# Decoder layer on eight cores: mask copies earlier in the level loop, one of them on ScalarE, the diagonal added to y, the gate product later

## What was changed

`MASKED` falls from 5 to 4. Level 4's scores are copied by ScalarE in four pieces of 16 partitions, behind the two tanh of the gate. VectorE does each level's masked copy before the other work of that level, and G's add, r u k and V's mixing each move one or more levels later. The masked copy of the diagonal into `at` (128x512) is gone; instead VectorE forms y from PSUM as v * dsum + at*v, in place of ScalarE's two copies of y. On TensorE the products between the levels are reordered; the diagonal's products move behind level 6, and the second gate product (Wg2, two products of 256 columns) moves from behind level 6 to behind the cross product of y. The conversions `high` are split differently on ScalarE.

```diff
-MASKED = 5
+MASKED = 4
@@ ScalarE
-            high(WHOLE, 9)
+            high(WHOLE, 7)
             act.wait_ge(g1_pe, 1)
             a.activation(g1a[:], bank[7][:, 0:S], ACT.Tanh)
             a.activation(g1b[:], bank[7][:, S:2 * S], ACT.Tanh).then_inc(g1_done, 1)
-            high(9, 10)
-            act.wait_ge(ds_pe, 1)
-            a.activation(dsum[:], bank[4][:, 0:NK * NH].rearrange("p (k n) -> p k n", k=NK), ACT.Copy).then_inc(ds_done, 1)
-            high(10, 12)
+            flat_at = at[:].rearrange("p k n t -> p (k n) t")
+            act.wait_ge(at_dve, MASKED)
+            for k in range(NK):
+                act.wait_ge(lv[k], 5)
+            h = 1 << MASKED
+            for o in range(0, P, 2 * h):
+                last = a.activation(flat_at[o:o + h, :, o + h:o + 2 * h], scores(MASKED)[o:o + h, :, o // 2:o // 2 + h], ACT.Copy)
+            last.then_inc(at_16, 1)
...
             a.activation(flat_at[0:HD, :, HD:P], scores(6)[0:HD], ACT.Copy).then_inc(at_act, 1)
+            act.wait_ge(lv_last, 1)
+            a.activation(at2[:], bank[0][:, 0:S].rearrange("p (n t) -> p n t", n=NH), ACT.Copy).then_inc(at_act, 1)
+            act.wait_ge(ds_pe, 1)
+            a.activation(dsum[:], bank[6][:, 0:NK * NH].rearrange("p (k n) -> p k n", k=NK), ACT.Copy).then_inc(ds_done, 1)
             act.wait_ge(g_pe, 1)
             a.activation(gg[:], bank[7][:, 0:S], ACT.Copy).then_inc(g_done, 1)
-            act.wait_ge(lv_last, 1)
-            a.activation(at2[:], bank[0][:, 0:S].rearrange("p (n t) -> p n t", n=NH), ACT.Copy).then_inc(at_act, 1)
-
-            for k in range(NK):
-                act.wait_ge(y_pe, k + 1)
-                a.activation(y[:, k], bank[Y[k]][:, 0:C], ACT.Copy).then_inc(y_done, 1)
+            high(7, 10)
...
-            high(12, 14)
+            high(10, 13)
...
-            high(14, EX)
+            high(13, EX)
@@ VectorE, level loop (behind the scaling of rp)
-                if j == 0:
-                    add_own(G_)
-                    own_products()
-                elif j == 1:
-                    mix_in(V_)
                 if j < MASKED:
...
                     v.copy_predicated(dst, msk, src).then_inc(at_dve, 1)
-                if j == MASKED:
-
-                    dve.wait_ge(ds_done, 1)
-                    dve.wait_ge(at_dve, MASKED)
-                    v.copy_predicated(at[:].rearrange("p k n t -> p (k n) t"),
-                                      ident.bitcast(I32).unsqueeze(1).to_broadcast([P, NK * NH, P]),
-                                      bc(dsum[:].rearrange("p k n -> p (k n)"), [P, NK * NH, P])).then_inc(at_dve, 1)
+                if j == 1:
+                    add_own(G_)
+                elif j == 2:
+                    own_products()
+                elif j == 3:
+                    mix_in(V_)
@@ VectorE
             def head_moments(k):
-                dve.wait_ge(y_done, k + 1)
+                dve.wait_ge(ds_done, 1)
+                dve.wait_ge(y_pe, k + 1)
                 for n in range(NH):
+                    v.scalar_tensor_tensor(y[:, k, head(n)], vv[:, k, head(n)], dsum[:, k, n:n + 1], bank[Y[k]][:, head(n)],
+                                           ALU.mult, ALU.add).then_inc(y_done, 1)
+                for n in range(NH):
+                    dve.wait_ge(y_done, k * NH + n + 1)
                     v.bn_stats(gst[:, k * NH + n, :], y[:, k, head(n)]).then_inc(gn_st, 1)
@@ TensorE
+            V = bank[5][:, S:2 * S]
...
-                if j >= 2:
+                if j == MASKED + 2:
+                    pe.wait_ge(at_16, 1)
+                elif j >= 2:
                     pe.wait_ge(at_dve, j - 1)
...
             level(1)
-            pe.wait_ge(x5_dve, 1)
-            t.matmul(bank[7][:, 0:S], W["Wg1"][:, 0:P], x5[:, G_], start=True, stop=True)
+            pe.wait_ge(wv_step, 3)
+            for k in range(NK):
+                t.matmul(V[:, tile(k)], xT[:, 1 + k * P:1 + (k + 1) * P], WvTc[:], start=k == 0, stop=False)
             level(2)
             pe.wait_ge(wq_step, 3)
             t.matmul(bank[6][:, 0:C], W["wk"], wqc[:], start=True, stop=True).then_inc(mq_pe, 1)
+            level(3)
+            pe.wait_ge(x5_dve, 1)
+            t.matmul(bank[7][:, 0:S], W["Wg1"][:, 0:P], x5[:, G_], start=True, stop=True)
+            level(4)
             t.matmul(bank[7][:, S:2 * S], W["Wg1"][:, GR - P:GR], x5[:, G_], start=True, stop=True).then_inc(g1_pe, 1)
-            level(3)
-
-            pe.wait_ge(ruk_done, 1)
-            for k in range(NK):
-                last = t.matmul(bank[4][:, k * NH:(k + 1) * NH], ruk[:, tile(k)], W["hsel"], start=True, stop=True)
-            last.then_inc(ds_pe, 1)
-            level(4)
-
-            pe.wait_ge(wv_step, 3)
+            level(5)
             pe.wait_ge(mixed_done, NS)
             for k in range(NK):
-                t.matmul(bank[5][:, tile(k)], xT[:, 1 + k * P:1 + (k + 1) * P], WvTc[:], start=k == 0, stop=False)
-            level(5)
-            for k in range(NK):
-                last = t.matmul(bank[5][:, tile(k)], mixed[:, V_, tile(k)], WvTc[:], start=False, stop=k == NK - 1)
+                last = t.matmul(V[:, tile(k)], mixed[:, V_, tile(k)], WvTc[:], start=False, stop=k == NK - 1)
             last.then_inc(v_pe, 1)
             level(6)
-            pe.wait_ge(g1_done, 1)
-            t.matmul(bank[7][:, 0:S], W["Wg2a"], g1a[:], start=True, stop=False)
-            t.matmul(bank[7][:, 0:S], W["Wg2b"], g1b[:], start=False, stop=True).then_inc(g_pe, 1)
+            pe.wait_ge(mq_done, 1)
+            pe.wait_ge(ruk_done, 1)
+            for k in range(NK):
+                last = t.matmul(bank[6][:, k * NH:(k + 1) * NH], ruk[:, tile(k)], W["hsel"], start=True, stop=True)
+            last.then_inc(ds_pe, 1)
...
                 last = t.matmul(bank[Y[1]][:, head(n)], at2[:, n, :], vv[:, 0, head(n)], start=False, stop=n == NH - 1)
             last.then_inc(y_pe, 1)
-
-
+            pe.wait_ge(g1_done, 1)
+            t.matmul(bank[7][:, 0:S], W["Wg2a"], g1a[:], start=True, stop=False)
+            t.matmul(bank[7][:, 0:S], W["Wg2b"], g1b[:], start=False, stop=True).then_inc(g_pe, 1)
 
             def yT(k):
-                pe.wait_ge(y_done, k + 1)
+                pe.wait_ge(y_done, (k + 1) * NH)
```

More of the change, by code:

```diff
@@ L230, in decoder_layer @@
         kq_up = [sem(f"kq_up{k}") for k in range(NK)]
-        tot_up, at_dve, at_act = sem("tot_up"), sem("at_dve"), sem("at_act")
+        tot_up, at_dve, at_16, at_act = sem("tot_up"), sem("at_dve"), sem("at_16"), sem("at_act")
         lv_last, y_pe, y_done = sem("lv_last"), sem("y_pe"), sem("y_done")
@@ L440, in _ @@
             a.activation(g1b[:], bank[7][:, S:2 * S], ACT.Tanh).then_inc(g1_done, 1)
-            high(9, 10)
-            act.wait_ge(ds_pe, 1)
-            a.activation(dsum[:], bank[4][:, 0:NK * NH].rearrange("p (k n) -> p k n", k=NK), ACT.Copy).then_inc(ds_done, 1)
-            high(10, 12)
+            flat_at = at[:].rearrange("p k n t -> p (k n) t")
[6 more added lines that the diff above has]
+            last.then_inc(at_16, 1)
             act.wait_ge(v_pe, 1)
-            a.activation(vv[:], bank[5][:, 0:S].rearrange("p (k n) -> p k n", k=NK), ACT.Copy).then_inc(v_done, 1)
+            a.activation(vv[:], bank[5][:, S:2 * S].rearrange("p (k n) -> p k n", k=NK), ACT.Copy).then_inc(v_done, 1)
             for k in range(NK):
                 act.wait_ge(lv[k], 6)
-            act.wait_ge(at_dve, MASKED + 1)
-            flat_at = at[:].rearrange("p k n t -> p (k n) t")
             for o in (0, 2 * LR):
@@ L973, in keys @@
                 pe.wait_ge(d_ctx, 16)
+                pe.wait_ge(ds_done, 1)
                 c = slice(part * S, (part + 1) * S)
@@ L977, in _ @@
             level(0)
+            pe.wait_ge(h_done, 3)
             miu(V_)
             level(1)
-            pe.wait_ge(x5_dve, 1)
-            t.matmul(bank[7][:, 0:S], W["Wg1"][:, 0:P], x5[:, G_], start=True, stop=True)
+            pe.wait_ge(wv_step, 3)
+            for k in range(NK):
+                t.matmul(V[:, tile(k)], xT[:, 1 + k * P:1 + (k + 1) * P], WvTc[:], start=k == 0, stop=False)
             level(2)
@@ L984, in _ @@
             t.matmul(bank[6][:, 0:C], W["wk"], wqc[:], start=True, stop=True).then_inc(mq_pe, 1)
+            level(3)
+            pe.wait_ge(x5_dve, 1)
+            t.matmul(bank[7][:, 0:S], W["Wg1"][:, 0:P], x5[:, G_], start=True, stop=True)
+            level(4)
             t.matmul(bank[7][:, S:2 * S], W["Wg1"][:, GR - P:GR], x5[:, G_], start=True, stop=True).then_inc(g1_pe, 1)
-            level(3)
+            level(5)
+            pe.wait_ge(mixed_done, NS)
+            for k in range(NK):
+                last = t.matmul(V[:, tile(k)], mixed[:, V_, tile(k)], WvTc[:], start=False, stop=k == NK - 1)
+            last.then_inc(v_pe, 1)
+            level(6)
+            pe.wait_ge(mq_done, 1)
             pe.wait_ge(ruk_done, 1)
             for k in range(NK):
```

(15 more changed lines are left out.)

## The computation

```python
def wkv6(r, k, v, w, u):          # per core 2 sequences of T=128, 2 heads of 64
    dT = exp(w)
    def step(S, (rt, kt, vt, dt)):
        kv = vt[..., :, None] * kt[..., None, :]
        yt = einsum('bnj,bnij->bni', rt, S + uu[..., None, :] * kv)
        S = S * dt[..., None, :] + kv
        return S, yt
...
w = td_miu + tanh(w_in @ tdA) @ tdB
k = k_in @ Wk.T * exp(minimum(w, 0))
v = v_in @ Wv.T
r = r_in @ Wr.T
g = tanh(g_in @ Wg1) @ Wg2
y = wkv6(r, k, v, w, u)
yn = (y - mean(y)) / sqrt(var(y) + eps) * gamma + beta     # mean, var per head
x = x + (yn * g) @ Wo.T
...
x = x + cross_attention(layernorm(x), ctx)
x = x + mixture_of_experts(layernorm(x))
```

## Where the time went without the edit

| what | value |
|---|---|
| time, median of 3 runs | 65.53 us (65.46 to 65.7) |
| the profiled execution, its time | 66.16 us |
| span of its slowest core (core 1) | 64.4 us, the other cores 62.5 to 63.7 |
| TensorE / VectorE / ScalarE / GpSimd busy | 90% / 72% / 54% / 41% |
| chain that ended last | TensorE 78%, DMA 9%, VectorE 6%, issue 2% |
| chain between 18.8 and 33 us | TensorE alone, but for pieces of up to 0.07 us |
| copy of g out of PSUM (ScalarE, line 459) | 25.25 us, 0.38 us long |
| last matmul of y (line 1024) | ends at 26.98 us |
| first transpose of x1 (line 1057) | 29.50 us |

### One profiled run, no edit

The page is one execution under the profiler, slowest core; times in us unless marked ns, Lnnn a source line. Parts: engine busy times, 40 slices in busy tenths (PEclk is TensorE's granted clock), DMA queues, the critical chain, the costliest instruction groups (busy, mean ns, idle before and its releaser), DMA issues.

```text
span 64.4 us, 1307 instructions; the slowest of 8 cores (62.5 to 64.4 us)
## 1 busy us (share of the span) xinstructions
PE 57.7 (90%) x393; PEld 47.5 (74%) x393; DVE 46.1 (72%) x177; ACT 34.9 (54%) x106; POOL 26.5 (41%) x54
## 2 busy tenths in 40 slices
PE   4993399999969999999999997999999999999940
PEld 1330289876647877886479955999999999999930
DVE  4272795368899896599785475499999994958960
ACT  5200149998507998524996901289224938584200
POOL 6234130001836859089604842000000999986000
PEclk9999999999999999999999999999999999999999
DMA  0897899999998200000000000000000000000002
GB/s 0 215 181 227 260 344 290 302 283 321 332 344 329 84 0 5 0 0 0 0 5 0 0 0 10 0 0 0 0 0 0 0 0 15 0 0 0 0 0 81
DMA packets 2023, 5.84 MB, mean 91 GB/s; under 512 B 224, under 2 KB 608, under 8 KB 2016
## 3 DMA queue, kind: packets, MB, share of 16 engines
q1 hardware_dynamic: 2016, 5.76, 29.9%
HBM read 5.63 MB, written 0.13 MB: 89 GB/s over the span
## 4 chain that ended last, share of the span: by engine, by line
PE 78%; DMA 9%; DVE 6%; issue 2%; SPq 1%; ACT 0%; DVEq 0%
PE ps L1137 13%; DMA early<-in_early 9%; PE ps L969 6%; PE ps L1127 6%; PE ps L1126 6%; PE ps L1125 5%; PE ps L1094 5%; PE ps L900 3%; PE ps L1078 3%; PE ps L1086 3%; PE ps L1064 3%; PE ps L933 2%; PE ps L975 2%; PE ps L1052 1%; PE ps L1017 1%
## 5 line engine op out<-in xcount | busy, mean ns | idle before, releaser
L357 POOL TENSOR_TENSOR wl<-wffn,wh 128x256 fp32r<-128x256 f32 x15 | 10.5, 734 | 13.9 <-DVE r_tw L825 11.0
L1137 PE MATMUL ps<-wffn,aa 128*128 128x128 f32 x72 | 10.5, 276 | 0.0
L514 ACT ACTIVATE sg<-ps 128x256 f32<-128x256 f32 x16 | 5.9, 385 | 7.1 <-PE ps L1127 7.0
L1125 PE MATMUL ps<-xfh,wh 128*128 128x256 f32 x30 | 9.6, 319 | 0.0
L1137 PEld LDWEIGHTS ps<-wffn,aa 128*128 128x128 f32 x72 | 9.3, 192 | 0.2 <-DVE aa L846 0.2
L1127 PE MATMUL ps<-xfh,wl 128*128 128x256 f32 x30 | 8.5, 285 | 0.0
L1126 PE MATMUL ps<-xfl,wh 128*128 128x256 f32 x30 | 8.5, 283 | 0.0
L900 PE MATMUL ps<-junk 128*128 128x512 bf16 x22 | 6.8, 464 | 0.9 <-DVE junk L554 0.9
L846 DVE TENSOR_TENSOR aa<-sg,ps 128x256 f32<-128x256 f32 (+1 forms) x17 | 6.7, 398 | 1.3 <-PE ps L1137 0.7
L863 DVE SCALAR_TENSOR_TENSOR xtok<-ps,r_tw,xtok 128x128 f32<-128x128 f32 x20 | 6.0, 343 | 0.8 <-PE ps L1137 0.8
L327 POOL TENSOR_TENSOR rstd<-ve,neghalf 128x1 f32<-128x1 f32 (+1 forms) x6 | 3.8, 632 | 6.0 <-DVE ve L538 6.0
(11 more groups left out here) (192 smaller groups left out, 124.3 us busy)
## 6 DMA issues: line engine op xcount, KB each, us to landing
wffn<-in_wffn SPq DMA_DIRECT2D x6, 576.0 KB, 12.5
early<-in_early SPq DMA_DIRECT2D x1, 408.0 KB, 5.7
proj<-in_proj SPq DMA_DIRECT2D x1, 384.0 KB, 6.6
post<-in_post SPq DMA_DIRECT2D x1, 352.0 KB, 7.9
gproj<-in_gproj SPq DMA_DIRECT2D x1, 280.0 KB, 7.0
ctxT<-in_ctxT SPq DMA_DIRECT2D x1, 256.0 KB, 8.2
xmix<-in_x_mix SPq DMA_DIRECT2D x1, 192.0 KB, 2.6
ints<-in_ints SPq DMA_DIRECT2D x1, 168.0 KB, 6.5
```

The costliest lines, as they stand in the source:

```text
L357: g.tensor_tensor(wl[:, e - WHOLE], wffn[:, e, 0:2 * C], wh[:, e - WHOLE].bitcast(F32), ALU.subtract).then_inc(wl_done, 1)
L514: a.activation(sg[:, e % DEPTH, :], gate, ACT.Silu).then_inc(sg_done, 1)
L1125: t.matmul(dst, hi, xfh[:], start=True, stop=False)
L1137: last = t.matmul(y_at(e, h), aa[:, e % DEPTH, tile(h)], wffn[:, e, 2 * C:3 * C], start=e <= E, stop=e != E)
```

## Measured

The kernel now needs 2.0% more time.

| | before | after |
|---|---|---|
| time, median of 6 runs each | 65.62 us (65.46 to 65.94) | 66.92 us (66.86 to 67.52) |
| ratio | 1 | 1.020 (95%: 1.016 to 1.024) |
| span of the slowest core of the profiled execution | 64.4 us (core 1) | 65.5 us (core 2) |

The change makes the kernel slower by 1.30 us. The granted clock of the profiled executions lies between 0.996 and 1.0 on all cores in both, so it plays no part. One of seven executions of the kernel before that ran beside the last two experiments was in a slower state of the chip (68.99 us, one core's granted clock at 0.949) and is left out.

The account below looks back on a forecast made before the run. The prediction took TensorE's own work as the bound from 18.8 us on. A loss of 2.0 us behind y minus a gain of 1.0 ahead, plus perhaps 0.1 to 0.2 for a third conversion, gave 66.7 us, range 66.0 to 67.4.

Parts of the forecast that it names:

- That x1 would be late because gate 0 waits for g and tile 1's y waits behind gate 0: Behind y on VectorE: cross product to x1 takes 4.5 us, where it was 2.5; x1 about 1.0 us later net.
- That TensorE's own work is the limit here, so that only the order around it counts: From 18.8 us on, the chain of waits is TensorE's own work; only the order around it gains or loses.
- That the cross product would end 1.0 us earlier: Ahead of y: early masked copy and gate product's departure, part given back, end the cross product at 26.0 us, not 26.98.
- foreseen in kind: In the level loop: VectorE needs some 1.35 us for each of three levels; level 6 waits for ScalarE's four pieces.
- the gate product's 1.06 us: On TensorE: the second gate product, 1.06 us, leaves the stretch ahead of y and comes after the cross product.
- That a third conversion of expert weights on ScalarE, ahead of the exponentials, adds 0.1 to 0.2 us: On ScalarE, behind x1: the third conversion ahead of the exponentials may add 0.1 to 0.2 us.
- The sum: Whole kernel: x1 about 1.0 us later, 0.1 to 0.2 possibly added behind it, 66.7 us; slower by over 0.5%: 85%.
- The rival, levels at TensorE's own pace and a time of 65.1 us: Level loop: no VectorE idle, cross product ends near 24.9, x1 0.1 us earlier, 65.1 us; faster by over 0.5%: 7%.

Follow-up runs that it names:

- the last two experiments: Kernel before with y formed on VectorE alone, 66.49 us; kernel before with that and the second gate product behind the cross product, 67.36 us.

## Afterwards

### Why the prediction was right, and which sizes were off

**The main cause.** The kernel got 1.30 us slower (65.62 to 66.92 us) because work moved into the stretch between y and the residual x1, above all the second gate product. Points in a trace are counted here from the first matmul of the level loop, that of level 0, on the same core. From the end of the cross product (the last matmul of y) to the first transpose of x1 it was 2.51 us and became 4.31, while the cross product ended only 0.56 us earlier. With the gate product alone moved behind the cross product in the old kernel, this stretch took 3.77 us, x1 came 1.25 us later, exactly as late as in the changed kernel, and the time was 66.70 us against 65.58. Ahead of y the product had been free: with it gone TensorE waited 0.87 us for ScalarE's copy of level 5, and the cross product ended at 11.27 us, where it was 11.28. Behind y gate 0 (the product of tile 0 with g) waits for it, and VectorE, whose written order is moments 0, gate 0, moments 1, gate 1, stands idle 1.05 us at gate 0 in the changed kernel while the products of tile 1's y are ready. With both moments written ahead of both gates the changed kernel took 66.41 us in place of 66.92, and x1 came 0.85 us earlier.

**The second cause, and why undoing one part does not undo the loss.** VectorE now forms y in two operations for each tile (0.46 to 0.47 us), which makes its unbroken row up to x1 3.9 us long, where it was 3.0. Alone in the old kernel this made the stretch 3.15 us and x1 0.57 us later, and took 66.49 us against 65.72. Both parts together in the old kernel took 67.36 us, with a stretch of 4.32 us, as in the changed kernel; they delay x1 by 1.58 us and not by the 1.82 of their sum. With the gate product put back in the changed kernel the stretch shrank from 4.31 to 3.16 us, but the cross product ended 0.83 us later: x1 came 0.31 us earlier, and the time was 66.90 us, nothing gained that it shows. So the late product costs 1.25 us at x1 when it is added to the old kernel and 0.31 when it is taken out of the new one; 0.93 us of the delay stays without it.

Point by point, what had been forecast:

- **That x1 would be late because gate 0 waits for g and tile 1's y waits behind gate 0** was right. The way from the cross product to x1 was forecast at 4.5 us and measured at 4.31; it had been 2.5. The gate product, forecast at 1.06 us, took 0.95 on this way, the two operations of tile 1's y 0.46 in place of 0.55.
- **That TensorE's own work is the limit here, so that only the order around it counts**, held for the old kernel alone. With the gate product moved in the old kernel TensorE waited for ScalarE; in the changed kernel it waited for ScalarE's pieces ahead of level 6, and behind y the chain that ended last ran over VectorE (10% of the span in all, 6% before). That VectorE holds x1 back behind y the forecast did say.
- **That the cross product would end 1.0 us earlier** was the term mis-sized: counted from level 0, it ended 0.56 us earlier (10.72 against 11.28). The early masked copy did bring level 2 forward by 0.82 us, but the other work of VectorE (its rows for the three levels that take it took 1.48, 1.25 and 1.23 us, forecast at 1.35 each) and the wait of 0.28 us for ScalarE's four pieces took it back, so that level 6 started only 0.12 us earlier. This had been foreseen in kind. The forecast also booked the gate product's 1.06 us as time saved ahead of y, and named nothing for the diagonal's products, 0.54 us, which the change puts into that same stretch behind level 6: from the start of level 6 to the end of the cross product it is 3.05 us in place of 3.49, only 0.44 less. In the old order the product was worth 0.0, as the move alone shows. In the new loop it was worth 0.83 us (the cross product ended at 11.55 with the product put back): there TensorE has no wait to fill behind level 6.
- **That a third conversion of expert weights on ScalarE, ahead of the exponentials, adds 0.1 to 0.2 us** was nearly right: from x1 to the attention's products it is 4.59 us against 4.35, 0.24 us more.
- **The sum**: forecast 1.0 later at x1 and 0.1 to 0.2 behind it, 66.7 us; measured 1.24 later at x1 and 0.24 behind it, 66.92 us. By x1, added in this order: +1.25 for the late gate product, +0.33 for forming y on VectorE beside it, -0.34 for the new loop. That x1 came so close to the forecast owes something to luck: it had 0.4 us too much gain ahead of the end of the cross product and 0.2 us too much loss behind it, and these two offset in part. The time's +1.30 us is 0.18 less than the 1.48 us that 1.24 and 0.24 make; the start of level 0 on the slowest core differs from one execution to the next, and the trace of one execution of each doesn't resolve more. The changed kernel also loads 136 KB in place of 168 KB for its masks, but no earlier start of level 0 shows by it: averaged over the eight cores it is 14.65 to 14.88 us in the four kernels with the smaller load and 14.64 to 14.98 in the four with the larger.
- **The rival, levels at TensorE's own pace and a time of 65.1 us**, did not come about: TensorE waited 0.53 us at level 3 and 0.28 us at level 6.

What stays open: beside the late gate product the new loop brings x1 0.34 us forward; with the product ahead of y it costs as much (x1 at 14.71 us against 14.36 with the old loop, y formed on VectorE in both). The traces show two things that differ. In the old loop three conversions stand in ScalarE's order ahead of the copy of level 5 that TensorE waits for, and in the new one they stand elsewhere and the wait is gone; and in the new loop the diagonal's products stand behind level 6, so that with the gate product ahead of y too the first y waits for their sum, `dsum`. No run moves one of these alone, nor has the new loop with y copied by ScalarE. Moving the four pieces of level 4's copy ahead of the two tanh brought x1 0.35 us forward.

### What to carry to other kernels

A piece of work that the chain of waits names on a busy engine may still be free, as the gate product was here: if another engine's chain ends just as late, the piece fills a wait. Before moving it, find what the next instruction would wait for without it. And where a product moves behind the path, look at who consumes it and what stands behind that consumer in its engine's order: here the work of another tile, ready and independent, sat behind the gate. Work taken from a stretch where an engine has room and put into its unbroken row can be a loss even when its busy time falls: VectorE's fell from 46.1 to 45.8 us by the change, and forming y on it alone brought x1 0.57 us later. When two changes share one stretch, undo each in the new kernel and add each to the old one: here the two answers for the gate product were 0.31 and 1.25 us.

### What the runs showed of the hardware

ScalarE's time for the copies out of PSUM did not fall with the number of partitions: 32x128 took 0.26 to 0.27 us and 128x128 0.28, 64x256 and 128x256 both 0.38. Four pieces of 16x64, 0.21 us each, took 0.88 us in a row. So splitting one level's copy into four by partitions took more than twice the time of one copy of 128x256.
